# Softmax denominators from a 64-column matrix of ones, in the layout of the outputs

### Which function is being tuned?

```python
scores = jnp.einsum('bqhd,bkhd->bhqk', q, k) * SCALE
scores = SOFTCAP * jnp.tanh(scores / SOFTCAP)
mask = (j <= i) & (j > i - WINDOW)
scores = jnp.where(mask, scores, NEG)
p = jax.nn.softmax(scores, axis=-1)
o = jnp.einsum('bhqk,bkhd->bqhd', p, v).reshape(b, s, NH * D)
return o @ Wo.T
...
h = jax.nn.relu(jnp.einsum('bsd,fd->bsf', x, Wq1) + b1)
out = jnp.einsum('bsf,df->bsd', h, Wq2) + b2
```

### Which lines change?

The matrix of ones gets 64 columns, and two matmuls over 512 columns of P replace the four over 256: each puts the sums of its half of P on 64 partitions, in the layout of `ops`. The reciprocal then writes all of `R` directly, from 128 x 512 elements instead of 128 x 256, and the five copies, the tile `rden` and its semaphore go. `ones_bf` moves to another address in SBUF.

```diff
-        rden = at("rden", S1, 256, F32)
         R = at("R", S1 + KB, 512, F32)
-        ones_bf = at("ones_bf", M0 + 1024, 32, BF16)
+        ones_bf = at("ones_bf", S1, 64, BF16)
...
-                    for q in range(4):
-                        mm = pe.matmul(den[32 * q:32 * q + 32, 0:256], ones_bf[:, :],
-                                       Pt[:, q * 256:(q + 1) * 256], start=first, stop=last,
-                                       tile_position=None if q == 0 else (0, 32 * q))
+                    for h in range(2):
+                        mm = pe.matmul(den[64 * h:64 * h + 64, :], ones_bf[:, :],
+                                       Pt[:, h * 512:(h + 1) * 512], start=first, stop=last,
+                                       tile_position=None if h == 0 else (0, 64))
...
                 if u >= 1:
-                    ve.wait_ge(sem["dve_rep"], 5 * u)
-                ve.reciprocal(rden[:, :], den[:, 0:256]).then_inc(sem["dve_rec"], 1)
+                    ve.wait_ge(sem["dve_norm"], u)
+                ve.reciprocal(R[:, :], den[:, :]).then_inc(sem["dve_rec"], 1)
                 ve.wait_ge(sem["dve_rec"], u + 1)
-                if u >= 1:
-                    ve.wait_ge(sem["dve_norm"], u)
-                ve.tensor_copy(R[:].rearrange("p (h x) -> p h x", h=2),
-                               rden[:, :].unsqueeze(1).broadcast_to((128, 2, 256))).then_inc(sem["dve_rep"], 1)
-                ve.wait_ge(sem["dve_rep"], 5 * u + 1)
-                for q in range(4):
-
-                    to = q ^ 1
-                    ve.tensor_copy(R[32 * to:32 * to + 32, (q % 2) * 256:(q % 2) * 256 + 256],
-                                   rden[32 * q:32 * q + 32, :]).then_inc(sem["dve_rep"], 1)
-                ve.wait_ge(sem["dve_rep"], 5 * u + 5)
                 ve.tensor_tensor(QT[:, qt * 1024 + p * 512:qt * 1024 + p * 512 + 512], ops[:, :], R[:, :],
                                  ALU.mult).then_inc(sem["dve_norm"], 1)
```

More of the change, by code:

```diff
@@ L351 @@
     "act_cast", "act_mag", "act_sign", "act_tanh", "act_exp", "act_gen",
-    "dve_const", "dve_red", "dve_gam", "dve_lt", "dve_mask", "dve_q", "dve_gen", "dve_rec", "dve_rep", "dve_norm",
+    "dve_const", "dve_red", "dve_gam", "dve_lt", "dve_mask", "dve_q", "dve_gen", "dve_rec", "dve_norm",
     "dve_bn1", "dve_mv1", "dve_x2bf", "dve_bn2", "dve_mv2", "dve_out",
```

### Where does the old version spend its time?

The page is one execution under the profiler, slowest core; times in us unless marked ns, Lnnn a source line. Parts: engine busy times, 40 slices in busy tenths (PEclk is TensorE's granted clock), DMA queues, the critical chain, the costliest instruction groups (busy, mean ns, idle before and its releaser), DMA issues.

```text
span 1053.7 us, 17323 instructions; the slowest of 8 cores (1040.0 to 1053.7 us)
## 1 busy us (share of the span) xinstructions
PE 886.9 (84%) x6076; PEld 462.8 (44%) x6100; DVE 511.4 (49%) x805; ACT 664.7 (63%) x789; POOL 161.2 (15%) x130
## 2 busy tenths in 40 slices
PE   2948899883413799999999999998999999999997
PEld 1513344331101374465356436534653564475673
DVE  0476468998457634433543533353354234533322
ACT  4678789887969476667667666665766576530010
POOL 0021011000110400500330140032014003303300
PEclk9958799896555799999999999999999999999999
DMA  8945885667477000110010011001101100110100
GB/s 263 337 126 197 262 298 171 242 227 243 180 275 244 37 2 1 41 41 1 1 56 27 1 41 41 1 2 41 41 1 41 41 1 1 41 40 1 41 1 40
DMA packets 26867, 97.20 MB, mean 92 GB/s; under 512 B 3232, under 2 KB 3360, under 8 KB 26784
## 3 DMA queue, kind: packets, MB, share of 16 engines
q1 hardware_dynamic: 26784, 96.10, 27.1%
HBM read 87.70 MB, written 8.39 MB: 91 GB/s over the span
## 4 chain that ended last, share of the span: by engine, by line
PE 71%; DVE 10%; issue 7%; DMA 5%; ACT 5%; SPq 1%; DVEq 0%; ACTq 0%; POOLq 0%; POOL 0%
PE gen L653 21%; PE gen L639 19%; PE ops L598 7%; PE gen L547 7%; PE gen L616 5%; PE sc L573 5%; PE den L603 5%; ACT P L726 2%; DVE rden L867 2%; DMA G<-w2p 2%; DVE W2q L849 2%; DVE R L877 1%; DMA T<-w2p 1%; SPq L497 1%; PE gen L537 1%
## 5 line engine op out<-in xcount | busy, mean ns | idle before, releaser
L719 ACT ACTIVATE sc<-sc 128x1024 f32<-128x1024 f32 x256 | 248.0, 1007 | 176.1 <-PE sc L573 175.2
L726 ACT ACTIVATE P<-sc,cm 128x1024 bf16<-128x1024 f32 x256 | 273.2, 1122 | 11.2 <-PE den L603 7.7
L639 PE MATMUL gen<-x2T,W1q 128*128 128x256 bf16 x2048 | 235.5, 274 | 11.4 <-DVE hT L926 7.7
L653 PE MATMUL gen<-W2q,hT 128*128 128x512 fp8e4 x1024 | 233.2, 383 | 9.9 <-DVE xr L936 8.7
L639 PEld LDWEIGHTS gen<-x2T,W1q 128*128 128x128 fp8e4 x2048 | 197.5, 98 | 45.2 <-issue 16.6
L573 PE MATMUL sc<-QT,KT 64*128 64x512 bf16 x512 | 92.4, 411 | 96.6 <-ACT P L726 94.6
L653 PEld LDWEIGHTS gen<-W2q,hT 128*128 128x128 bf16 x1024 | 97.2, 98 | 130.5 <-issue 19.4
L926 DVE TENSOR_SCALAR hT<-gen,b_sb 128x256 bf16<-128x256 f32 x128 | 55.9, 478 | 177.4 <-PE gen L639 177.4
L755 ACT ACTIVATE hT<-gen,b_sb 128x256 bf16<-128x256 f32 x128 | 54.0, 477 | 127.5 <-PE gen L639 127.3
L598 PE MATMUL ops<-P,V 128*64 128x512 bf16 x512 | 113.2, 439 | 7.1 <-DVE P L860 7.0
L936 DVE TENSOR_TENSOR xr<-gen,xr 128x512 f32<-128x512 f32 x32 | 22.1, 690 | 149.9 <-PE gen L653 149.9
(11 more groups left out here) (77 smaller groups left out, 702.4 us busy)
## 6 DMA issues: line engine op xcount, KB each, us to landing
T<-w2p SPq DMA_DIRECT2D x42, 512.0 KB, 5.6
T<-w1p SPq DMA_DIRECT2D x34, 512.0 KB, 6.9
T<-xp SPq DMA_DIRECT2D x28, 512.0 KB, 9.2
xr<-xres SPq DMA_DIRECT2D x16, 512.0 KB, 3.3
out<-xr SPq DMA_DIRECT2D x16, 512.0 KB, 2.6
T<-wqp SPq DMA_DIRECT2D x8, 512.0 KB, 7.9
G<-w1p SPq DMA_DIRECT2D x8, 512.0 KB, 11.9
T<-wop SPq DMA_DIRECT2D x8, 512.0 KB, 8.9
```

Of the source, the lines that this page charges most:

```text
L639: mm = pe.matmul(bank(key)[:, k * 256:(k + 1) * 256], W1q[:, w0:w0 + 128], x2T[:, dc * 256:(dc + 1) * 256], start=(dc == 0), stop=(dc == 7))
L653: mm = pe.matmul(bank(key)[:, :], hT[:, fc * 256 + (t % 2) * 128:fc * 256 + (t % 2) * 128 + 128], W2q[:, fc * 1024 + h * 512:fc * 1024 + h ...
L719: act.activation(sc[i][:, :], sc[i][:, :], AF.Tanh, scale=1.0 / 240.0).then_inc(sem["act_tanh"], 1)
L726: act.activation(P[PLAN.slot[j, i]][:, :], sc[i][:, :], AF.Exp, bias=cm30[:, :], scale=30.0).then_inc(sem["act_exp"], 1)
```

### What were the times without the change?

| | |
|---|---|
| median of 3 runs | 1056.45 us (1056.05 to 1057.02) |
| profiled execution | 1055.21 us, span of its slowest core 1053.7 us |
| TensorE (PE) matmuls busy, whole span | 886.9 us (84%) |
| VectorE (DVE), ScalarE (ACT), GpSimd (POOL) | 511.4, 664.7, 161.2 us |
| PE busy in 200 to 300, 300 to 400 us | 54.95, 60.42 of 100 us; granted clock 0.70, 0.72 |
| PE busy in 400 to 500, 600 to 700, 800 to 900 us | 97.23, 98.07, 95.42 of 100 us; clock 0.98, 1.00, 0.98 |
| chain that ended last, by engine | PE 71%, DVE 10%, issue 7%, DMA 5%, ACT 5% |

### Faster or slower?

The edit saved 2.6% of the run time.

The kernel after takes 1029.75 us (median) against 1056.43 us before. The ratio is 0.9738, 95% interval 0.9721 to 0.9755. A change of +20.5 us was forecast; -27 us came. One of the four runs after, 1118.6 us, was in a slower state of the chip, with a lower clock on one half of the cores, and is left out of the ratio.

The account below looks back on a forecast made before the run. TensorE was taken to set the time from about 400 to 935 us, with ScalarE, VectorE and weight loads sharing the path before; 17.5 + 4 - 1 gave about +20.5 us, so 1077 us, range 1069 to 1084.

Parts of the forecast that it names:

- The price of the new denominators: TensorE's new denominator set, two 64-column matmuls, was priced at 0.33 to 0.34 us, 0.11 us more per tile of 128 keys.
- the term of +17.5 us in the TensorE-bound stretch: Between 400 and 935 us, 159 tiles at 0.11 us more each add 17.5 us, nearly all on the path.
- The 4 us: For the 97 earlier tiles most of the extra is hidden; 4 us of some 13 counted.
- 1 us on the path at most: VectorE's normalisation shrinks from 4.5 to 4.3 us, saving 0.15 us in each of 32 units, at most 1 us.
- The other side, as named beforehand,: Fixed reciprocal cost and overlapping denominator pairs take some 0.8 us of each early normalisation off the path: 1050 us; faster 0.04.

Follow-up runs that it names:

- TensorE's part of the change alone: Kernel before with two 64-column denominator matmuls over 512 columns instead of four, VectorE keeping its 256-column reciprocal and five copies: 1040.9 us, ratio 0.9852.
- VectorE's part alone: Kernel after with the four 32-column denominator matmuls of before, one reciprocal reading 256 sums twice into 512 columns, no copies: 1044.2 us, ratio 0.9881 to before.

### Why was the prediction wrong?

The change made the kernel 27 us faster (1056.4 to 1029.75 us, ratio 0.9738, interval 0.9721 to 0.9755); 1077 us had been forecast. **The main cause is TensorE's: when a set of matmuls on column tiles of the array follows a set on tiles of another width, some 0.12 us is exposed at full clock; when the width stays, nothing is.** Before, 64-column weighted values and 32-column denominators alternated, so every set paid. After, all are 64 columns wide, and only the first set of a run pays: the other pairs of weighted values take 0.22 us instead of 0.34. With TensorE's part of the change alone the kernel took 1040.9 us, some 16 us less than before; VectorE's part alone brought some 13 us (ratios 0.9852 and 0.9881, multiplied 0.9735).

- *The price of the new denominators, the step that failed.* They were priced at the 0.33 to 0.34 us that the pair of weighted values, the same shape, took in the trace. That figure was right for a pair whose neighbours have another width. It consists of about 0.22 us of streaming and 0.12 us of change of width, and the change of kernel takes the second away. Measured after: 0.22 us. The row was read as a property of the instruction, where it was a property of the instruction and what stood before it. The trace before could have shown this. Its scores take 0.32 us for two matmuls and 0.54 us for four, so 0.32 for a first pair and 0.22 for a second:

```profile
501.34 0.32 PE sc L573 x2
518.55 0.54 PE sc L573 x4
```

- *The weighted values were left out of the sum.* Their instructions are not touched, but 54 us of them on the chain of the slowest core in 391 to 937 us became 43.5 us, while the denominators went from 36 to 35 us. So the term of +17.5 us in the TensorE-bound stretch was in truth about -11 us.
- *What is exposed.* When the width changes, the next set's weights are loaded only as its own matmuls start, 0.34 us after the start of the weighted values. When it stays, they are loaded beside the running matmuls, in the kernel after at most 0.03 us after that start. This holds in the kernels before and after and in those of the experiments.
- *The size of the price was right.* With 32-column denominators streamed over 512 columns the width still changed at each set, and the kernel took 1065.5 us, 21.3 us more than the same kernel with streams of 256. The forecast for that doubling was 17.5 us in the TensorE-bound stretch and 4 us earlier; as the mean of the cores it was 15.7 and 4.8 us. Only the condition was not given. The 4 us had been stated without a working; that they came near is luck.
- *Width, not count, length or address.* With six matmuls a tile instead of four, the denominators over 256 columns each but all 64 wide, the kernel took 1029.9 us, the time of the change. With the matmuls of before, merely ordered so that sets of one width stand together, it took 1038.0 us, 2% under before (ratio 0.9804). With 32-column denominators and the matrix of ones at its new address, each set still paid.
- *VectorE, "1 us on the path at most".* The normalisation (from the reciprocal to the multiplication into QT) was said to shrink from 4.5 to 4.3 us; it shrank from 4.48 to 4.15. VectorE's part alone brought about 13 us (1044.2 us, ratio 0.9881). The step that failed is to count the path share in the normalisation's own units. It stands ahead of evictions in VectorE's queue, and TensorE waits for those. On the slowest cores these waits, from about 390 us to the last normalisation, fell from 15.3 to 11.2 us. The granted clock, which falls to 0.50 behind some of the waits, stood there for 13.2 us of a core's time between 390 and 1000 us before and for 2.6 us with VectorE's part alone; since TensorE runs at half speed there, that is an estimated 5.3 us. (In the kernel after it is 5.5 us.) Another 2.3 us went in the first 390 us. One copy also took 1.93 us instead of 0.43 while GpSimd ran, and TensorE's wait behind it was 2.38 us, against 0.54 without the copies.
- *What is open.* With one copy put in to lengthen the shorter normalisation again, to 4.39 us, the kernel took 1049.2 us (ratio 0.9914, 0.9892 to 0.9935), so only some 3.5 to 5 us of VectorE's 13 came back, and the intervals overlap. The clock stood at 0.50 for only 3.0 us a core there. So nearly the whole length came back, but not the falls of the clock; whether the copy that is stretched beside GpSimd or the last 0.09 us brings them was not tested. In the first 390 us the whole change gained 7.6 us as the mean of the cores, its two parts alone 2.4 and 2.3 us; why the parts do not add up there was not tried.
- *The other side, as named beforehand,* was 1050 us, by a large fixed cost of the reciprocal, TensorE losing nothing and early normalisations leaving the path. Its direction was right, but the reciprocal has no such cost (1.75 to 3.35 us for twice the columns), and it, too, left out that neighbours get faster.

The Trainium skill, page "TensorEngine Tiling (Array Packing)", section "Tiling Modes", says that changing the tiling mode, not merely the tile, drains TensorE. The traces here agree, and give the price: 0.34 against 0.22 us for the same pair.

The Trainium skill, page "SBUF — State Buffer", section "Who interferes with whom", says that some copies of VectorE and GpSimd's instructions hold a shared pair of ports exclusively. The copy of 1.93 us, which ended soon after GpSimd's addition, agrees with that; no run here tested it by itself.

### What carries over to other kernels?

Keep matmuls of one tile shape together, by giving neighbours the same shape or by ordering them, even where a set then streams more columns; and price a matmul from a row whose neighbours have the shapes that it will have. The worth of a short operation of another engine is not its own length: look at what stands behind it in its queue, and at TensorE's clock after the waits.

### What did the runs show of the hardware that was not expected?

- A change of the width of column tiles costs about 0.12 us at full clock, each way between 64 and 32 columns (0.34 against 0.22 us, 0.33 against 0.22 us, 0.22 against 0.11 us); two matmuls of 64 columns over 512 follow each other at 0.22 us a pair, weight loads included. In the kernel after, where the width is kept, the next set's weights are loaded 0.21 us ahead of its matmuls; after a change of width they are not loaded ahead.
- Doubling the columns of an fp32 reciprocal read from PSUM, 256 to 512 on 128 partitions, took it from 1.75 to 3.35 us: no saving by size.
- TensorE's clock did not follow the wait's length alone. Before, on the slowest core, it fell after waits of 2.36, 3.14 and 1.61 us, and not after waits of 2.01 and 2.38 us. In the kernel after it fell behind a wait of 1.26 us on six cores and not on the two others; with VectorE's part alone it fell behind the same wait, 1.27 us, on none.
